# Seven of eight experts on slots, their results scattered back one expert at a time, and 64 experts' gates spread by repeated reads from device memory

**Profiler page.** How to read it: one execution, slowest core, us unless ns; L and a number is a source line. 1 busy time by engine, 2 the same in 40 slices (tenths; PEclk the granted TensorE clock), 3 DMA queues, 4 the chain that set the end, 5 groups by cost and what they waited for, 6 DMA issues and landing times. The chain is left out here.

```text
span 1680.6 us, 26312 instructions
## 1 busy us (share of the span) xinstructions
PE 1212.1 (72%) x8862; PEld 713.3 (42%) x8862; DVE 1078.4 (64%) x2195; ACT 862.7 (51%) x1441; POOL 430.2 (26%) x600
## 2 busy tenths in 40 slices
PE   1699998999992003588885777835788876559996
PEld 1365665656661003444444454624122224424442
DVE  2498998989965768877655311269788865433334
ACT  1387887878851003756663222228477774223333
POOL 3076786766861002200000610532000000000000
PEclk9699999999995555989996689959699998659998
DMA  4211121211201200000000021200000002000000
GB/s 150 65 60 59 60 71 57 69 59 60 68 20 22 61 5 1 1 2 2 2 2 26 27 74 57 65 11 1 1 1 1 1 1 73 1 0 0 0 0 25
DMA packets 50084, 52.96 MB, mean 32 GB/s; under 512 B 10570, under 2 KB 44467, under 8 KB 49536
## 3 DMA queue, kind: packets, MB, share of 16 engines
q1 hardware_dynamic: 45424, 47.42, 9.3%
q0 software_dynamic: 2048, 3.38, 0.7%
q10 hardware_dynamic: 2496, 0.62, 0.3%
HBM read 44.36 MB, written 7.08 MB: 31 GB/s over the span
## 5 line engine op out<-in xcount | busy, mean ns | idle before, releaser
L1584 ACT ACTIVATE softmax_probs<-bank 128x512 f32<-128x512 f32 (+1 forms) x448 | 231.7, 570 | 128.8 <-PE bank L1493 68.0
L1549 DVE TENSOR_REDUCE softmax_neg_max<-bank 128x2 f32<-128x1024 f32 (+1 forms) x192 | 218.8, 1176 | 59.0 <-PE bank L1449 34.0
L846 DVE SCALAR_TENSOR_TENSOR units_convolved<-bank,ssm_taps,units_convolved 128x509 f32<-128x509 f32 x192 | 143.1, 745 | 13.9 <-ACT units_convolved L756 8.9
L1481 PE MATMUL bank<-attn_q_split,attn_k_split 64*128 64x512 bf16 (+3 forms) x512 | 103.9, 352 | 48.5 <-ACT softmax_probs L1584 25.3
L1507 PE MATMUL bank<-softmax_probs,attn_v 128*32 128x512 f32 (+3 forms) x1024 | 121.2, 547 | 6.7 <-ACT softmax_probs L1584 6.6
L936 POOL TENSOR_TENSOR units_c_decayed<-units_c_decayed,units_b_c_t 128x768 f32<-128x768 f32 x64 | 116.5, 1820 | 20.8 <-ACT units_b_c_t L769 20.8
L2321 ACT ACTIVATE moe_hidden<-bank,experts_moe_b 128x512 f32<-128x512 f32 x80 | 55.0, 687 | 99.1 <-PE bank L2290 99.1
L629 PE MATMUL bank<-ssm_x_t,ssm_w_conv 128*128 128x512 f32 x144 | 85.7, 679 | 27.5 <-DVE units_b_c_t L846 17.0
L1442 PE MATMUL bank<-attn_k_split,attn_q_split 64*128 64x512 bf16 (+3 forms) x512 | 95.5, 365 | 12.7 <-DVE softmax_neg_max L1549 6.1
L2341 DVE TENSOR_TENSOR moe_hidden_gated<-moe_hidden,bank 128x512 f32<-128x512 f32 x64 | 44.0, 688 | 85.8 <-ACT moe_hidden L2321 85.8
L700 PE MATMUL bank<-units_m,units_h_dt 128*64 128x128 f32 x1024 | 92.0, 279 | 1.1 <-DVE units_gated L895 1.1
(11 more groups left out here) (391 smaller groups left out, 2834.6 us busy)
## 6 DMA issues: line engine op xcount, KB each, us to landing
units_c_decayed<-scratch_cum_decay SPq DMA_DIRECT2D x64, 384.0 KB, 3.4
experts_first_w<-in_ffn_w_dram SPq DMA_DIRECT2D x16, 256.0 KB, 3.1
scratch_slots_in<-early_zeros SPq DMA_DIRECT2D x5, 320.0 KB, 4.3
moe_slot_rows<-scratch_slots_in SPq DMA_DIRECT2D x6, 256.0 KB, 4.4
scratch_slots_out<-moe_slot_results SPq DMA_DIRECT2D x6, 256.0 KB, 3.3
ssm_w_conv<-in_ssm_winT_dram SPq DMA_DIRECT2D x1, 1152.0 KB, 9.2
ssm_x_t<-in_ssm_xT_dram SPq DMA_DIRECT2D x4, 256.0 KB, 5.5
ssm_w_gate<-in_ssm_winT_dram SPq DMA_DIRECT2D x1, 1024.0 KB, 11.5
```

The lines of the kernel that those rows point to most:

```text
L846: ve.scalar_tensor_tensor(rows[:, HALO:], ps[CONV_BANK][:, HALO - lag:SEQ - lag], cw[:, tile, k:k + 1], rows[:, HALO:], ALU.mult, ALU.add) ...
L1481: mm = pe.matmul(ps[S2[n % RING_S]][:, j * w:(j + 1) * w], heads(ks_all, 2 * gg + two[j], i, slice(lo + kt * P, lo + (kt + 1) * P)), heads ...
L1549: ve.tensor_reduce(dst[:, :, two[0]], src, AX, ALU.max, negate=True).then_inc(s1_read, 1)
L1584: ac.activation(pt[:, kt % 2, i, two[0]:two[-1] + 1, q0:], ps[S2[n % RING_S]][:, 0:len(two) * w].rearrange("p (j q) -> p j q", q=w), ACT.E ...
```

**Timings so far.**

| | us |
|---|---|
| runs | 1679.22, 1684.35, 1680.95 (median 1680.95) |
| profiled execution, its own time | 1682.37 |
| its span in the trace | 1680.6 |
| TensorE busy | 1212.1 (72%) |
| VectorE busy | 1078.4 (64%) |
| ScalarE busy | 862.7 (51%) |
| GpSimd busy | 430.2 (26%) |
| layer 0 experts, from first transposes to the next norm | 932.67 to 1105.41 |
| layer 1 router and experts | 1456.61 to about 1669.4 |

**Reference program.**

```python
# layer 0: 8 experts of 128 -> 512 -> 128, at most 512 tokens each
gates = softmax(flat @ Wgate); top_inds = top_k(gates, 2)
pos = cumsum(mask, axis=0) * mask - 1; keep = (pos < capacity) & mask      # capacity 512
exp_in[e, pos] = flat                                                      # kept tokens alone
exp_out = gelu(exp_in @ W1[e] + b1) @ W2[e] + b2
moe = sum over the 2 choices of exp_out[e, pos] * gate * keep
# layer 1: 64 experts of 128 -> 32 -> 128, 8 chosen, gates normalised over the 8
out = sum over e of gate[e] * (silu(x @ w1[e] + b1[e]) @ w2[e] + b2[e]) + shared experts
```

**Patch.**

- `DENSE_LAST` becomes empty: experts 1 to 7 are sparse, 7 x 512 slots. Expert 0 stays dense.
- A row of the table has 130 numbers: the token's 128, a mark (1 + token + 2048 x choice) and its gate. h has two copies, one for each choice; the router fills in marks and gates, and ScalarE copies h.
- The results go to a table with one row per token and choice. As soon as an expert's result, multiplied by the gate from its slot rows, is in SBUF, GpSimd writes it out by 4 indirect transfers to the rows that the marks name. Empty slots (mark 0) get a target out of bounds.
- When all 28 have landed, SyncE reads the table back by 8 plain transfers, and VectorE adds two tiles per block without gates.
- All eight experts' weights are loaded in the norm stage ahead, by 16 transfers.
- The zero fills are 7 + 8 transfers.
- Layer 1: no bf16 parts and no spread product. The gates in f32 are turned, each block into its own bank, copied out and written to device memory by SyncE. In the loop SyncE reads, for each step, 4 gate rows with each repeated to 32 partitions (256 KB) into a ring of 8 buffers. The hidden units are mixed on the host so that partition p belongs to expert p mod 4 of the step.

```diff
-DENSE_LAST = list(range(E0 - 1, E0))
+DENSE_LAST = list(range(E0 - 0, E0))
+ROW = P + 2
@@ dtw_stage, SyncE
-            for k in range(FILLS0):
-                sp.dma_start(fill[:, k * width:(k + 1) * width], K["zeros"][:]).then_inc(K["cleared"], 16)
-            sp.dma_start(rows_out[SLOTS:SLOTS + P, :], K["zeros"][:, 0:P]).then_inc(K["cleared"], 16)
+            for k in range(len(SPARSE)):
+                sp.dma_start(rows_in[k * SEQ:(k + 1) * SEQ, :].rearrange("(p c) d -> p (c d)", p=P), K["zeros"][:]).then_inc(K["cleared"], 16)
+            for k in range(2 * NB):
+                sp.dma_start(results[k * SEQ:(k + 1) * SEQ, :].rearrange("(p c) d -> p (c d)", p=P), K["zeros"][:, 0:SEQ]).then_inc(K["cleared2"], 16)
@@ route_top2_stage
+            ac.activation(h[:, 1, :, 0:P], h[:, 0, :, 0:P], ACT.Copy)
...
+            ve.tensor_tensor(ok[:], comb[:], bc(own, 1, TILES), ALU.mult).then_inc(vec, 1)
+            ve.wait_ge(vec, 32)
+            for j in range(2):
+                ve.scalar_tensor_tensor(pick[:, j], rank[:], float(j), ok[:], ALU.is_equal, ALU.mult).then_inc(vec, 1)
+            ve.wait_ge(vec, 34)
+            ve.tensor_reduce(h[:, :, :, P + 1], pick[:], AX, ALU.add)
+            ve.tensor_copy(h[:, :, :, P], early.slots[:, 2 * E0 + 1:].rearrange("p (j t) -> p j t", j=2))
@@ moe_top2_first
-    for e in range(2):
+    for e in range(E0):
@@ moe_top2_stage, GpSimd
-            g.wait_ge(stored, 16 * NS)
-            for t in range(TILES):
-                for j in range(2):
-                    n = j * TILES + t
-                    g.indirect_dma_start(back[:, t, j, :], None, rows_out,
-                                         bass.IndirectOffsetOnAxis(slot_u[:, n:n + 1], 0)).then_inc(returned[(2 * t + j) // GG], 16)
+            g.wait_ge(K["cleared2"], K["cleared2_total"])
+            for k in range(NS):
+                g.wait_ge(o_out, S0 + k + 1)
+                g.wait_ge(gated, 2 * (k + 1))
+                for c in range(TPB):
+                    g.indirect_dma_start(results, bass.IndirectOffsetOnAxis(target[:, k, c:c + 1], 0), yrow[:, k, c * P:(c + 1) * P], None,
+                                         bounds_check=2 * NB * SEQ - 1, oob_is_err=False).then_inc(stored, 16)
@@ moe_top2_stage, SyncE: the loads and stores go
             sp.wait_ge(scattered, 16 * 2 * TILES)
             for k in range(NS):
                 sp.dma_start(xrow[:, k], rows_in[k * SEQ:(k + 1) * SEQ, :].rearrange("(c p) d -> p c d", p=P)).then_inc(row_in[k], 16)
+            sp.wait_ge(stored, 16 * TPB * NS)
+            for b in range(NB):
+                for j in range(2):
+                    rows = slice((j * NB + b) * SEQ, (j * NB + b + 1) * SEQ)
+                    sp.dma_start(back[:, j, b * TPB:(b + 1) * TPB, :], results[rows, :].rearrange("(c p) d -> p c d", p=P)).then_inc(returned[b], 16)
@@ moe_top2_stage, VectorE
+                mark = xrow[:, k, :, P]
+                ve.tensor_scalar(empty[:, k], mark, 0.0, FAR, ALU.is_equal, ALU.mult).then_inc(gated, 1)
+                ve.wait_ge(gated, 2 * k + 1)
+                ve.scalar_tensor_tensor(target[:, k], mark, -1.0, empty[:, k], ALU.add, ALU.add).then_inc(gated, 1)
...
-                    ve.tensor_copy(yrow[:, sparse_no(u), :], ps[4 + u % 2][:]).then_inc(o_out, 1)
+                    ve.tensor_tensor(yrow[:, k, :].rearrange("p (c d) -> p c d", d=P), ps[4 + u % 2][:].rearrange("p (c d) -> p c d", d=P),
+                                     bc(xrow[:, k, :, P + 1], 2, P), ALU.mult).then_inc(o_out, 1)
...
+            for b in range(NB):
+                take_back(b)
@@ route_top8_stage
+        @block.sync
+        def _(sp):
+            gates, sent = spread
+            for b in range(NB):
+                sp.wait_ge(t_out, b + 1)
+                sp.dma_start(gates[b], combT[:, b * SEQ:(b + 1) * SEQ]).then_inc(sent[b], 16)
...
-            pe.wait_ge(vec, 14)
+            pe.wait_ge(vec, 11)
             for b in range(NB):
-                if b:
-                    pe.wait_ge(t_out, 3 * b)
-                split, full = (ps[2][:].bitcast(BF16), ps[3][:].bitcast(BF16)), ps[4]
+                full = ps[2 + b]
@@ moe_top8_stage
+            for b in range(NB):
+                sp.wait_ge(sent[b], 16)
+                for f in range(FR):
+                    n = FR * b + f
+                    if n >= RING:
+                        m = n - RING
+                        sp.wait_ge(g_done, CR + FT * (m // FR) + m % FR + 1)
+                    src = gates[b, f * PER:(f + 1) * PER, :].unsqueeze(0).broadcast_to([HID1, PER, SEQ])
+                    sp.dma_start(wide[:, n % RING, :], src).then_inc(widened[n % RING], 16)
...
-                    if f < FR:
-                        pe.matmul(ps[2 + f % 2][:], spread[:, f, :], comb[f // (FR // SPLITS)][:, tok], start=True,
-                                  stop=True).then_inc(c_done, 1)
...
-                        ve.wait_ge(c_done, FR * b + f + 1)
-                        ve.tensor_tensor(gated[:, f % 2, :], hid[:, f % 2, :], ps[2 + f % 2][:], ALU.mult).then_inc(g_done, 1)
+                        ve.wait_ge(widened[f % RING], 16 * (FR // RING * b + f // RING + 1))
+                        ve.tensor_tensor(gated[:, f % 2, :], hid[:, f % 2, :], wide[:, f % RING, :], ALU.mult).then_inc(g_done, 1)
```

More of the change, by code:

```diff
@@ L1805, in moe_top2_stage @@
     NS = len(SPARSE)
-    GG = 4
-    rows_in, rows_out = scratch
-    rank, mask_s, slot_u = slots
+    rows_in, results = scratch
+    FAR = float(4 * NB * SEQ)
     with Stage(nc, "moe0") as s:
@@ L1982, in evict, with take_back @@
                 st.then_inc(o_out, 1)
-            def take_back(k, u):
-                ve.wait_ge(returned[k], 16 * GG)
-                ve.wait_ge(o_out, u)
+            def take_back(b):
+                rows = X[:, b * TPB:(b + 1) * TPB, :]
+                ve.wait_ge(returned[b], 32)
                 for j in range(2):
                     if j:
-                        ve.wait_ge(added, k + 1)
-                    for t in range(k * GG // 2, (k + 1) * GG // 2):
-                        st = ve.scalar_tensor_tensor(X[:, t, :], back[:, t, j, :], gate[:, j, t:t + 1], X[:, t, :], ALU.mult, ALU.add)
-                    if not j:
-                        st.then_inc(added, 1)
+                        ve.wait_ge(added, b + 1)
+                    ve.tensor_tensor(rows, rows, back[:, j, b * TPB:(b + 1) * TPB, :], ALU.add).then_inc(added if not j else kept, 1)
             ve.tensor_tensor(X[:], X[:], keep[:], ALU.add).then_inc(kept, 1)
@@ L2001, in _ @@
             ve.wait_ge(ct_out, 8)
-            ve.tensor_tensor(own[:], comb[:], bc(mask_s, 1, TILES), ALU.mult).then_inc(gated, 1)
-            ve.wait_ge(gated, 1)
-            for j in range(2):
-                ve.scalar_tensor_tensor(pick[:, j], rank[:], float(j), own[:], ALU.is_equal, ALU.mult).then_inc(gated, 1)
-            ve.wait_ge(gated, 3)
-            ve.tensor_reduce(gate[:], pick[:], AX, ALU.add).then_inc(gated, 1)
-            ve.wait_ge(gated, 4)
-            groups = iter(range(2 * TILES // GG))
             for u in range(len(units)):
@@ L2018, in _ @@
                     evict(u - 1)
-                    if u > SN + 1:
-                        for _ in range(2):
-                            take_back(next(groups), u)
                 if u == SN:
@@ L2025, in _ @@
                 evict(len(units) - 1)
-            for k in groups:
-                take_back(k, len(units))
+            ve.wait_ge(o_out, len(units))
+            for b in range(NB):
+                take_back(b)
 E1, TOP1, HID1 = 64, 8, 32
@@ L2247, in moe_top8_weights @@
     sb2 = early.sb2 = early.tile("sb2", [P, ES1])
-    spread = early.spread = early.tile("spread", [GROWS, FR, P], BF16)
     early.load(w1[:, 0:FR, :].rearrange("p f h -> p (f h)"), w["w1"])
@@ L2256, in moe_top8_weights, with moe_top8_stage @@
     early.load(sb2[:], w["sb2"])
-    early.load(spread[:], w["spread"])
-def moe_top8_stage(nc, K, early, comb, combT):
+def moe_top8_stage(nc, K, early, combT, spread):
     X, XT, ps, ident = K["X"], K["XT"], K["ps"], K["ident"]
@@ L2267, in moe_top8_stage @@
     CR = 2
+    RING = 8
+    gates, sent = spread
+    PER = P // HID1
     with Stage(nc, "moe1") as s:
-        w1, w2, b1, b2, sb2, spread = early.w1, early.w2, early.b1, early.b2, early.sb2, early.spread
+        w1, w2, b1, b2, sb2 = early.w1, early.w2, early.b1, early.b2, early.sb2
         bias = s.sb("bias", [P, 1])
```

140 lines of the change are left out of this document (52 added, 88 removed).

**Estimate beforehand.** Bounds: TensorE waiting for slot rows and late weights, a VectorE gather tail, and TensorE's instructions in the loop. Savings 46.2 + 13.5 + 7.3 = 67.0 us took 1682.4 to 1615.4 profiled, 1614 median; range 1602 to 1635.

**Effect.** The edit saved 4.3% of the run time.

The changed kernel takes 1610.14 us in the median of 4 runs (1604.46 to 1611.63), the kernel before 1682.38 (4 runs, 1679.22 to 1684.35): a ratio of 0.9566, 95% interval 0.9537 to 0.9595. The forecast was 1614.0 with a range of 1602 to 1635. The profiled execution took 1610.79 us with a span of 1609.0, where the prediction's sum for it was 1615.4.

A forecast was written before the change was run, and what follows sets the result against it.

The forecast's parts named there:

- The loop: 64-expert loop of layer 1: without the spread product a step falls from 1.94 to 1.83 us, 7.3 us saved.
- Router of the two-choice experts: Layer 0 router: operations after the last gate operation, formerly hidden beside TensorE, add 1.55 us to the path.
- First slot rows: Start of layer 0's sparse experts: the 4.65 us hole nearly closes, transposes at 983.1, second transposes at 988.4.
- The slow clock: TensorE after the first slot rows: a reduced clock would put the second transposes at 991.0, 2.6 us later.
- Seven experts without a hole: Layer 0 sparse experts: none waits for weights, 7.8 us per expert, TensorE ends at 1040.0.
- Scattering back: End of layer 0's expert stage: last write starts at 1046.2, read-back done at 1057.0, additions end at 1058.4.
- Rival A: Layer 0 sparse experts: GpSimd's slower writes become the bound, 29 us more, 1643 us; chance 0.05.
- Router of the 64 experts: Layer 1 router: four VectorE operations go and the new loop start is 1485.3, 13.5 us less.
- This wait is next in line; it takes half of the saving: Layer 1 loop: the down product's wait for ScalarE and VectorE holds two steps to at least 3.66 us.
- Rival B: Layer 1 loop: repeated gate reads come one at a time, 3.4 us each, 100 us more, 1714; chance 0.05.
- rival C: Alignment stage: fifteen zero fills go one by one and delay the transfers back 44 us, 1658; chance 0.02.
- Rival D: Layer 1 loop: the spread product was free, dropping it gives nothing, 1621 us; counted within the forecast's 0.85.

The follow-up runs named there:

- after_again: The changed kernel, unedited, timed once more on the same chip as the kernel before; 1608.58 us, ratio 0.9546.
- idle_product: The changed kernel with one unread bf16 product per step put back in layer 1's loop; one run, 1619.93 us.
- weights_ahead: The kernel before with all eight experts' weights loaded before the stage, nothing else changed; 1654.44 us against 1679.42, ratio 0.9841.
- psum_operand: The changed kernel with layer 1's multiplication taking its second operand from a PSUM bank, gate values left out; one run, 1604.11 us.
- ring_one: The changed kernel with one buffer for the repeated gate reads instead of eight; one run, 1719.18 us.

**Why the prediction came out as it did.**

The sum was 67.0 us, and the traces differ by 71.6: 45.2 in the expert stage (forecast 46.2), 13.2 in the router (13.5), 10.8 in the loop (7.3), and 2.4 in layer 1's attention, which the change doesn't touch. That the expert stage and the router come so close is partly luck: in other traces of unchanged code the expert stage is up to 4.3 us shorter, and the router 2.2 (37.00 for 39.16 in *after_again*). The loop's miss isn't of this kind.

**Router of the two-choice experts.** TensorE began the stage 33.20 us after the norm instead of 31.68, 1.5 us later for the forecast 1.55 and 0.5. The sixteen loads took 10.01 us to issue, more than the 7.4 forecast and less than the upper bound, and ended with the norm: 0.5 late was forecast, and TensorE's next stage, the router, began at 911.26 instead of 911.29, 0.1 late counted from the norm.

**First slot rows: two misses that cancel.** The slot transposes were forecast for 983.1 and came at 981.15. The last write started at 976.00 (976.15), but landed 2.2 us after its start, not after its end, and the first read took 2.9 and not 3.8; the dense units ended at 979.5, not 982.9, because TensorE had already run faster ahead of them (2.25 us for the first sixteen bias products where the trace of before has 3.78, and 9.21 for the first sixteen instructions of up products where it has 10.54). From there the forecast was 5.3 us to the second transposes, at full speed, and it was 6.84: the granted clock of that stretch was 0.75, a mix of 1.2 and 2.4 GHz after 1.63 us of standing still. The slow clock that I had kept for the range did come. In *idle_product*, whose layer 0 is the same, TensorE waited 0.40 us for the slot rows instead of 1.63, the granted clock of that stretch was 1.00, and the same stretch took 5.60. The second transposes were forecast for 988.4 and stood at 987.99, by luck of the two.

**Seven experts without a hole.** A pitch of 7.69 us (7.8), TensorE ends at 1039.05 (1040.0), as the timeline above shows. *weights_ahead* shows that the weights were what TensorE waited for: with them there, the four holes are gone.

**Scattering back.** The last write at 1045.91 (1046.2), reads issued at 1048.09 (1048.4). The additions ended at 1059.8 instead of 1058.4: I had put two behind the last data, but the last block's data were there before the additions of the block ahead had ended, so that four of them, 2.97 us, stood in a row. Norm at 1060.12 with the ordinary boundary; GpSimd's drain ended ahead of it. That is 1.4 us behind the 1058.7 forecast; as the forecast had taken 0.5 us off the saving for the loads besides, the stage missed by 1 us. Rival A fell: the writes cost 1.275 us each under evictions too.

**Router of the 64 experts.** Counted from the norm before it, each of the forecast moments holds within 0.05 us up to SyncE's last issue; TensorE began 0.36 later than forecast. The first multiplication waited for ScalarE and not for the reads.

**The loop, the term that was mis-sized.** "This wait is next in line; it takes half of the saving" is the step that failed. The 2.80 us from up to down product in the earlier trace rows were read as the chain of ScalarE and VectorE. They are TensorE's own queue: up 0.86, spread 0.22, the down product before 0.86, the next up 0.86, together 2.80. What the chain itself takes shows where the queue doesn't cover it, in the changed kernel: 2.63 us, so (2.63 + 0.86) / 2 = 1.745, and it costs 0.03 a step over the bare stream where the forecast gave it 0.11.

Only half of the 0.17 us between 2.80 and 2.63 is slack that the rows of before could have shown. There the down product came 0.24 us after VectorE's end, in the changed kernel 0.16 (1452.47 less 1452.31): 0.08 of slack. The other 0.09 is VectorE's start behind ScalarE, 0.12 us in before and 0.03 after. The row of ScalarE in before, beside the earlier trace rows, has it, 1574.78 less 1574.66:

```profile
1573.97 0.69 ACT L2321 ACTIVATE moe_hidden<-bank,experts_moe_b 128x512 f32<-128x512 f32 x1 [1.25 <-PE bank L2290]
```

Had the 0.12 stayed, an estimate from these rows is (2.72 + 0.86) / 2 = 1.79 us a step, halfway between the forecast and the measured one. Why it went is the cause that *psum_operand* and *idle_product* left open, so this part of the gain is shown but not explained. The price of the product by itself, put back in *idle_product*, is 10.3 us.

**Rival B and the zero fills.** The reads overlapped, and with eight buffers they cost 0.8 us. *ring_one* shows that the rival's price was sound: 3.4 us a step and 1714 us forecast, 3.45 to 3.9 and 1719 measured. The multiplication's 0.69 that comes on top of each read was missing from it. The fifteen fills were issued by 559.4, and SyncE's next wait ended at 570.61, where it was 570.85 before: rival C fell. Rival D fell with *idle_product*.

**The 2.4 us of attention.** Over the fourteen traces that stretch takes 301.7 to 305.9 us, whatever the edit, and cross attention 35.9 to 43.2. Windows of cross attention, in the changed kernel and then the same kernel again:

```profile
1362.47:1398.81 36.34, 24.88 (x122) 17.93 (x122) 17.81 (x62) 14.50 (x25) 0.00 (x0) 0.77 0.24 74
```

```profile
1359.28:1398.62 39.34, 27.88 (x122) 20.16 (x122) 17.80 (x61) 14.50 (x25) 0.00 (x0) 0.70 0.23 68
```

Equal counts on TensorE and an equal busy time of VectorE, TensorE's busy time 3.0 us longer, and a granted clock of 0.70 for 0.77: the 3 us are TensorE's clock, and no part of the change. So of the 71.6 us, 69.2 lie in the stretches that the change edits.

**What to carry to other kernels.**

An interval between two instructions of one engine is the length of a dependency chain only if the engine had nothing else to do in it. Add up that engine's own stream first; where the sum fills the interval, the chain may be shorter, and by how much has to be found at another place. In this kernel, moving one more expert from all tokens to slots paid only when the way back was spread over the experts: gathers that all wait for the last one turned a shorter TensorE into a longer stage, by 10.9 us. And when a pipeline is made deeper, count the start and end of each block before the steady step.

**What was not expected of the hardware.**

- A repeated read of 256 KB from device memory takes 2.9 us alone and can be had every 1.745 us with eight buffers; two buffers already bring the loop within 7.3 us of that.
- GpSimd's closing drain after the 32 gathers ended 5 to 6 us after the last of them had issued and held the block's end, 2.80 us where the boundary takes 0.32; after the 28 scattered writes it was over in 10.0 us, at 1051.9, 8 us before anything waited for it.
- The time of stretches that no edit touched moved between two traces of one kernel: by 3 us in attention and 3 in cross attention, the latter with a granted clock of 0.70 for 0.77, and by 5.5 us up to the norm of the expert stage. That is of the size of whole terms of this sum.
